# A quantised feed-forward stage: rows prepared one group earlier, another order of gates and products, half of one scaling on GpSimd

**Trace summary.** The page is one execution under the profiler, slowest core; times in us unless marked ns, Lnnn a source line. Parts: engine busy times, 40 slices in busy tenths (PEclk is TensorE's granted clock), DMA queues, the critical chain, the costliest instruction groups (busy, mean ns, idle before and its releaser), DMA issues.

```text
span 825.4 us, 14053 instructions
## 1 busy us (share of the span) xinstructions
PE 633.3 (77%) x3935; PEld 464.8 (56%) x3944; DVE 622.2 (75%) x1544; ACT 414.3 (50%) x698; POOL 210.0 (25%) x256
## 2 busy tenths in 40 slices
PE   5498489079999999677999999998525675567564
PEld 3386367057667766556888888887203343234333
DVE  5286368866566565786879888897598999899994
ACT  1243132032333333254647676667747976687664
POOL 6526364425544564200112222101000000000000
PEclk9599799689999999988989999999768887887797
DMA  8875345362112211330000000000000000000001
GB/s 324 278 280 174 103 142 170 107 221 60 54 56 71 64 51 36 96 114 1 1 0 0 0 0 0 0 1 2 4 0 0 27 13 13 25 25 13 13 26 52
DMA packets 30958, 53.99 MB, mean 65 GB/s; under 512 B 4974, under 2 KB 23807, under 8 KB 29761
## 3 DMA queue, kind: packets, MB, share of 16 engines
q1 hardware_dynamic: 24480, 39.02, 14.2%
q0 software_dynamic: 5568, 13.61, 4.7%
q10 hardware_dynamic: 864, 0.82, 0.3%
HBM read 39.38 MB, written 15.93 MB: 67 GB/s over the span
## 4 chain that ended last, share of the span: by engine, by line
PE 45%; DVE 25%; issue 13%; ACT 9%; another core or an unknown queue 3%; DMA 2%; SPq 2%; DVEq 1%; ACTq 0%; POOL 0%; POOLq 0%
PE quad L1146 9%; PE bank L1163 8%; PE quad L1095 5%; PE bank L1283 4%; PE quad L1267 3%; DVE hh L2191 2%; PE bank L1298 2%; DVE ctxs L1865 2%; PE quad L1154 2%; PE bank L1480 2%; DVE nS L2011 2%; DVE nM L2016 2%; DMA ctxs<-in_ctxT 2%; ACT x L772 2%
## 5 line engine op out<-in xcount | busy, mean ns | idle before, releaser
L1480 PE MATMUL bank<-dT,hqT 128*128 128x256 bf16 x256 | 53.2, 379 | 44.6 <-ACT hqT L992 44.6
L1146 PE MATMUL quad<-W1s,xts 128*128 x160 | 74.1, 603 | 0.1
L1163 PE MATMUL bank<-W2s,hidT 128*128 x320 | 72.5, 379 | 0.3 <-ACT hidT L724 0.3
L1163 PEld LDWEIGHTS bank<-W2s,hidT 128*128 128x128 f32 x320 | 60.0, 190 | 12.6 <-issue 5.3
L600 POOL TENSOR_TENSOR X<-fo,X 128x256 f32<-128x256 f32 (+1 forms) x32 | 21.8, 682 | 170.3 <-DVE fo L2033 156.5
L1480 PEld LDWEIGHTS bank<-dT,hqT 128*128 128x128 bf16 x256 | 32.1, 133 | 56.8 <-ACT hqT L992 47.2
L720 ACT ACTIVATE hid<-hid 128x512 f32<-128x512 f32 x40 | 25.3, 633 | 75.2 <-DVE hid L1770 75.2
L1283 PE MATMUL bank<-nVB,nPT 128*128 128x34 f32 x512 | 63.0, 279 | 0.0
L1283 PEld LDWEIGHTS bank<-nVB,nPT 128*128 128x128 f32 x512 | 59.6, 191 | 3.7
L549 POOL DMA_INDIRECT x_after_ffn<-row,niU x40 | 39.4, 984 | 69.5 <-DVE row L1782 51.9
L1770 DVE TENSOR_TENSOR hid<-quad,b1s 128x512 f32<-128x512 f32 x40 | 27.7, 691 | 34.1 <-PE quad L1146 26.6
(11 more groups left out here) (321 smaller groups left out, 1521.1 us busy)
## 6 DMA issues: line engine op xcount, KB each, us to landing
row<-rows_by_expert SPq DMA_DIRECT2D x38, 134.0 KB
W1s<-in_ctxO SPq DMA_DIRECT2D x4, 1024.0 KB, 7.8
ctxs<-in_ctxT SPq DMA_DIRECT2D x4, 1024.0 KB
W1s<-in_W SPq DMA_DIRECT2D x8, 512.0 KB
W2s<-in_W SPq DMA_DIRECT2D x8, 512.0 KB
out<-yo SPq DMA_DIRECT2D x16, 256.0 KB, 2.1
X<-x_after_ffn SPq DMA_DIRECT2D x7, 516.0 KB, 6.9
b1s<-in_b SPq DMA_DIRECT2D x1, 2048.0 KB
```

The source lines that it names most:

```text
L1146: ins = pe.matmul(bank[2 + u % 2][:], xt[:, u, c, :], W1s[:, bass.ds(ex, 1), c, :].rearrange("p o s -> p (o s)"), start=c == 0, stop=c == ...
L1163: ins = pe.matmul(bank[6 + u % 2][:, 0:D], hidT[:, u % 2, c, :], W2s[:, bass.ds(ex, 1), c, :].rearrange("p o s -> p (o s)"), start=c == 0, ...
L1480: ins = pe.matmul(bank[(1, 7)[u // 2]][:, (u % 2) * D:(u % 2 + 1) * D], hqT[:, u % 2, c, :], dT[:, c, :], start=c == 0, stop=c == FT - 1)
```

**Starting point.**

| what | value |
|---|---|
| median of three runs | 828.4 us (827.97 to 837.17) |
| profiled execution, its time | 827.16 us |
| its span | 825.4 us |
| busy share of the span | PE 77%, DVE 75%, ACT 50%, POOL 25% |
| 740 to 760 us, a stretch of 20 us in the stage | DVE busy 18.67 us, ACT 15.24, PE 12.19, POOL 0.00, granted TensorE clock 0.74 |

**Computes.**

```python
def fake_quant_nvfp4(x, global_scale):
    xb = x.reshape(sh[:-1] + (sh[-1] // BLOCK, BLOCK))
    amax = jnp.max(jnp.abs(xb), axis=-1, keepdims=True)
    sc = jnp.clip(amax / FP4_MAX * global_scale, 0.0, FP8_MAX)
    sc8 = sc.astype(jnp.float8_e4m3fn).astype(jnp.float32)
    dq = sc8 / global_scale
    safe_dq = jnp.where(dq == 0.0, 1.0, dq)
    a = jnp.clip(jnp.abs(xb) / safe_dq, 0.0, FP4_MAX)
    q = jnp.sign(xb) * _FP4_VALS[jnp.digitize(a, _FP4_MIDS)]
    return (q * dq).reshape(sh)

gate_out = nvfp4_linear(x, gate_w, s_in[0])
up_out = nvfp4_linear(x, up_w, s_in[0])
hidden = jax.nn.silu(gate_out) * up_out
return nvfp4_linear(hidden, down_w, s_in_down[0])
...
x = x + _L1_ffn_ref(_layernorm(x, axis=-1), ...)
```

**Change tried.**

- Rows of group g+2, not g+1, are quantised during group g; those of group 1 before the first group. The maxima of hidden values and rows no longer go through one `block_scales` pass but through two (256 and 64 wide instead of 320).
- `hidden_scaled(1)`, the division of the second pair (128x2048), moves from VectorE to GpSimd, in all 8 groups. GpSimd starts when VectorE has quantised the first pair, and VectorE waits for it (`s_vp`) before the third product.
- TensorE issues gate of two tiles and up of one before it turns the first pair of hidden values; the second up, the third gate, two downs, the fourth gate and the last two ups follow behind that in this order. Before, all four tiles' gates and ups came first, alternating, and then all turning and downs.
- ScalarE and VectorE take a matching order; both results of the group before are written after the first product.

```diff
--- before.py
+++ after.py
...
         s_dst, s_dsd, s_xq, s_xqT, s_xqe, s_gm, s_um, s_sil, s_hq, s_hT, s_hTe, s_dn, s_y = [
             sem(n) for n in ("s_dst", "s_dsd", "s_xq", "s_xqT", "s_xqe", "s_gm", "s_um", "s_sil", "s_hq", "s_hT", "s_hTe",
                              "s_dn", "s_y")]
+        s_iv, s_vp = sem("s_iv"), sem("s_vp")
         s_h, s_gs, s_nm2, s_x4 = sem("s_h"), sem("s_gs"), sem("s_nm2"), sem("s_x4")
         s_ax, s_ah, s_vx, s_vh, s_fx, s_fh = [sem(n) for n in ("s_ax", "s_ah", "s_vx", "s_vh", "s_fx", "s_fh")]
         s_out = sem2("s_out")
@@ -639,6 +641,18 @@
                 for k in range(1, SLOTS):
                     weight_scaled(k)
 
+            for g in range(NTILE // 4):
+                if g < NTILE // 4 - 1:
+                    pool.wait_ge(s_hq, 2 * g + 1)
+                else:
+                    pool.wait_ge(s_iv, 1)
+                if g:
+                    pool.wait_ge(s_fh, 2 * g)
+                pool.sem_inc(s_idle, 1)
+                inv = inv4[:, NBX + NBH // 2:NBX + NBH].rearrange("p (t b) -> p t b", t=2)
+                pool.tensor_tensor(wraw[:, 1, :].rearrange("p (t k b) -> p t k b", t=2, k=BLOCK),
+                                   hh[1][:].rearrange("p (t k b) -> p t k b", t=2, k=BLOCK),
+                                   inv.unsqueeze(2).broadcast_to([P, 2, BLOCK, inv.shape[2]]), ALU.mult).then_inc(s_vp, 1)
 
         @block.scalar
         def _(act):
@@ -975,51 +989,56 @@
                                ACT.Abs).then_inc(s_ah, 1)
 
             def hidden_half(g, p):
-                act.wait_ge(s_vh, g * 2 + (p + 1))
+                act.wait_ge((s_vh, s_vp)[p], g + 1)
                 act.mul(hf[p][:], top(wraw[:, p, :]), ABOVE).then_inc(s_fh, 1)
-
-            x_out(0)
-            tile_norm(1)
-            act.wait_ge(s_cdone, 3)
-            for u in range(4):
-                silu(u, u, first=u < 2)
-                if u:
-                    hidden_size(u - 1, u - 1)
-            hidden_size(3, 3)
 
             def hidden_out(g, u):
                 act.wait_ge(s_hT, g * 4 + (u + 1))
                 act.copy(hqT[:, u % 2].rearrange("p c t -> p (c t)"), bank[(6, 0, 6, 6)[u]][:].bitcast(BF16)).then_inc(s_hTe, 1)
 
-            def group(i, first=False, last=False):
-                t = i * 4 + 4
-                rows_half(i + 1)
-                if not first:
-                    hidden_out(i - 1, 2)
-                hidden_half(i, 0)
-                if not first:
-                    hidden_out(i - 1, 3)
-                x_out(i + 1)
-                hidden_half(i, 1)
+            x_out(0)
+            act.wait_ge(s_cdone, 3)
+            silu(0, 0, first=True)
+            silu(1, 1, first=True)
+            hidden_size(0, 0)
+            tile_norm(1)
+            silu(2, 2)
+            hidden_size(1, 1)
+            silu(3, 3)
+            rows_half(1)
+            hidden_size(2, 2)
+            hidden_size(3, 3)
+
+            def group(g, later=True, rows=True):
+                t = g * 4 + 4
+                x_out(g + 1)
+                if later:
+                    hidden_out(g - 1, 2)
                 silu(t, 0)
+                if later:
+                    hidden_out(g - 1, 3)
+                if rows:
+                    tile_norm(g + 2)
                 silu(t + 1, 1)
+                hidden_half(g, 0)
+                hidden_out(g, 0)
+                hidden_out(g, 1)
+                silu(t + 2, 2)
                 hidden_size(t, 0)
-                silu(t + 2, 2)
+                hidden_half(g, 1)
+                silu(t + 3, 3)
                 hidden_size(t + 1, 1)
-                silu(t + 3, 3)
+                if rows:
+                    rows_half(g + 2)
                 hidden_size(t + 2, 2)
                 hidden_size(t + 3, 3)
-                if not last:
-                    tile_norm(i + 2)
-                hidden_out(i, 0)
-                hidden_out(i, 1)
 
             NGR = NTILE // 4
             act.wait_ge(s_nm2, 5)
-            group(0, first=True)
+            group(0, later=False)
             with act.Fori(0, NGR - 3) as i:
                 group(i + 1)
-            group(NGR - 2, last=True)
+            group(NGR - 2, rows=False)
             for p in range(2):
                 hidden_out(NGR - 2, 2 + p)
                 hidden_half(NGR - 1, p)
@@ -1481,32 +1500,41 @@
                                     start=c == 0, stop=c == FT - 1)
                 ins.then_inc(s_dn, 1)
 
-            def ahead(i):
-                pe.wait_ge(s_xqe, i + 2)
-                for u in range(4):
-                    gate(i * 4 + (4 + u), u)
-                    up(i * 4 + (4 + u), u)
-
-            def first_halves(i):
-                hidden_in(i, 0)
-                hidden_in(i, 1)
-                down(i, 0)
-                hidden_in(i, 2)
-                down(i, 1)
+            def group(g, later=True):
+                t = g * 4 + 4
+                x_in(g + 1)
+                if later:
+                    hidden_in(g - 1, 2)
+                pe.wait_ge(s_xqe, g + 2)
+                gate(t, 0)
+                up(t, 0)
+                if later:
+                    down(g - 1, 2, turn=True)
+                gate(t + 1, 1)
+                if later:
+                    down(g - 1, 3)
+                hidden_in(g, 0)
+                hidden_in(g, 1)
+                gate(t + 2, 2)
+                up(t + 1, 1)
+                down(g, 0)
+                down(g, 1)
+                gate(t + 3, 3)
+                up(t + 2, 2)
+                up(t + 3, 3)
 
             NGR = NTILE // 4
-            x_in(1)
-            ahead(0)
-            first_halves(0)
-            with pe.Fori(0, NGR - 2) as k:
-                down(k, 2, turn=True)
-                x_in(k + 2)
-                down(k, 3)
-                ahead(k + 1)
-                first_halves(k + 1)
+            group(0, later=False)
+            with pe.Fori(0, NGR - 2) as i:
+                group(i + 1)
+            hidden_in(NGR - 2, 2)
             down(NGR - 2, 2, turn=True)
             down(NGR - 2, 3)
-            first_halves(NGR - 1)
+            hidden_in(NGR - 1, 0)
+            hidden_in(NGR - 1, 1)
+            down(NGR - 1, 0)
+            hidden_in(NGR - 1, 2)
+            down(NGR - 1, 1)
             down(NGR - 1, 2, turn=True)
             down(NGR - 1, 3)
 
@@ -2198,16 +2226,15 @@
                     v.scalar_tensor_tensor(yo[:, k], bank[(1, 7)[k]][:].rearrange("p (t d) -> p t d", t=2), gmx[:, 10:11],
                                            X2[:, bass.ds(g * 4 + (2 * k + 1), 2), 0:D], ALU.mult, ALU.add).then_inc(s_y, 2)
 
-            def group(g, later):
+            def group(g, later=True, rows=True):
 
                 t = g * 4 + 4
                 hidden_sizes(g, st)
-                rows_sizes(g + 1, st)
-                block_scales(slice(0, NBX + NBH), st)
-                rows_scaled()
+                block_scales(hid_c, st)
                 hidden_scaled(0)
-                rows_quantised(g + 1, st)
-                hidden_scaled(1)
+                if rows:
+                    rows_sizes(g + 2, st)
+                    block_scales(rows_c, st)
                 v.wait_ge(s_fh, g * 2 + 1)
                 clamped(hf[0][:], st)
                 rounded(hf[0][:], st)
@@ -2215,30 +2242,40 @@
                     v.wait_ge(s_hT, g * 4)
                 hidden_quantised(0)
                 product(t, 0)
+                if later:
+                    results(g - 1)
+                product(t + 1, 1)
+                v.wait_ge(s_vp, g + 1)
+                product(t + 2, 2)
+                if rows:
+                    rows_scaled()
                 v.wait_ge(s_fh, g * 2 + 2)
                 clamped(hf[1][:], st)
-                if later:
-                    results(g - 1, (0,))
-                product(t + 1, 1)
                 rounded(hf[1][:], st)
-                product(t + 2, 2)
+                product(t + 3, 3)
                 hidden_quantised(1)
-                product(t + 3, 3)
-                if later:
-                    results(g - 1, (1,))
-
-            for u in range(4):
-                product(u, u)
-            group(0, False)
-            with v.Fori(0, NTILE // 4 - 2) as i:
-                st.enter(i, 19)
-                group(i + 1, True)
-                st.leave(NTILE // 4 - 2)
+                if rows:
+                    rows_quantised(g + 2, st)
+
+            product(0, 0)
+            product(1, 1)
+            rows_sizes(1, st)
+            block_scales(rows_c, st)
+            rows_scaled()
+            product(2, 2)
+            product(3, 3)
+            rows_quantised(1, st)
+            group(0, later=False)
+            with v.Fori(0, NTILE // 4 - 3) as i:
+                st.enter(i, 24)
+                group(i + 1)
+                st.leave(NTILE // 4 - 3)
+            group(NTILE // 4 - 2, rows=False)
             g = NTILE // 4 - 1
             hidden_sizes(g, st)
```

(7 more changed lines are left out.)

**Outcome.** New time over old: 1.0284, so slower.

| what | before | after |
|---|---|---|
| median | 830.06 us (10 runs, 826.48 to 837.17) | 855.51 us (10 runs, 849.42 to 863.46) |
| ratio | | 1.0284 (95% interval 1.0235 to 1.0334): slower |
| span of the profiled execution | 825.4 us | 859.0 us |
| busy VectorE / TensorE / ScalarE / GpSimd | 622.2 / 633.3 / 414.3 / 210.0 us | 611.8 / 642.1 / 417.0 / 248.1 us |

A forecast was written before the change was run, and what follows sets the result against it. VectorE was taken as the bound: 25.2 us of work plus waits of 1.6 and 2 to 3.7 us gave 28.8 to 30.5 us a group, 4 to 16 us more over seven, prologue perhaps 3; predicted 836 us, range 817 to 850.

The forecast's parts named there:

- VectorE's work falls from 26.3 to 25.2 us a group: Per group on VectorE: the second division leaves, saving 2.2 us, and splitting the scales costs 1.0 us more.
- GpSimd needs at most 4.2 us, covered by 4 us of other work: Second division on GpSimd: at most 4.2 us for 128x2048, beside two products and the results on VectorE; little wait.
- ScalarE's wait of 1.1 us at the rows' maxima and 0.5 us at the conversion: VectorE waits while ScalarE fits copies, silus, norm and absolute values ahead of the first pair's conversion: 1.1 and 0.5 us.
- A wait of 2 to 3.7 us before the third product: VectorE, with 4.0 us of work after quantising the first pair, waits 2 to 3.7 us for a late up matmul.
- The price behind it, 6.0 to 7.7 us: TensorE's time from the first pair's quantising to the third product's up: turning, gates, ups and two downs, 6.0 to 7.7 us.
- the price of TensorE's matmuls: On TensorE: turning 1.06 us, a gate or an up about 0.9 us each, downs 0.9 to 1.55 us each.
- A group takes 0.6 to 2.3 us more: Each group of the changed stage: 28.8 to 30.5 us, which is 0.6 to 2.3 us more than before.
- The prologue may add 3 us: Ahead of the groups: row maxima now wait for a later norm, which may add 3 us.
- The tail stays: End of the kernel: set by ScalarE and TensorE, so its time was to stay the same.
- The strongest way to the other side: TensorE holds full clock, only ScalarE's wait is left: group 26.6 us, kernel 817 us; faster by over 2% had chance 0.08.

**Why the prediction was right in direction and too low in size.**

The prediction was 836 us (817 to 850), most likely within 2% of the kernel before; the kernel took 855.5 us, 2.8% more and outside of the range. Its own sum, 4 to 16 us in the groups and 3 us ahead of them, gave 835 to 847 us, so that 836 was already the low end of it.

**Main cause.** The changed kernel is slower because the new order of work makes VectorE wait: for ScalarE's norm, and for up matmuls that stand behind turnings and downs on a TensorE that has just been idle and runs at half its clock. VectorE's busy time in seven groups fell from 180.2 to 166.8 us, its idle time rose from 15.6 to 48.9 us. With the norm moved to the end of the group before and two downs moved behind the third up, the kernel took 833.7 us, a ratio of 1.0026 (0.9987 to 1.0066) to the kernel before instead of 1.0284: these two places of the order decide. By the profile the seven groups take 19.9 us more than before the change, and the part ahead of them 7.3 us more.

- *VectorE's work falls from 26.3 to 25.2 us a group* was right in kind; it measured 25.5 us. The division went to GpSimd (2.28 us), and the scales were split into a 256-wide and a 64-wide pass. But the saving meets a wait: with the division back on VectorE the kernel took 858.3 us, level within the noise, and a group 0.6 us more, not 2.2.
- *GpSimd needs at most 4.2 us, covered by 4 us of other work* was a little low, it took 4.53 us in these groups, and that did not matter: the third product was released by TensorE, not by GpSimd.
- *ScalarE's wait of 1.1 us at the rows' maxima and 0.5 us at the conversion* was mis-sized. It measured 1.8 to 2.6 us at the maxima and 0.2 us at the conversion. The chain ahead of the norm holds a gate and an up, which would take 1.8 us at the prediction's 0.9 us for four matmuls, read from a stretch at full clock; there they follow 6.1 us in which TensorE stood still, broken only by two rounds of turning, and took 2.9 us (1.7 the gate, 1.2 the up, start to start). That this is what makes the norm late is read from the rows; no run filled that pause.
- *A wait of 2 to 3.7 us before the third product* was right as a mechanism. For the second and third product together it measured 3.2 us in the best groups (1.2 and 2.1 us), 3.65 us in the mean and 4.6 us in one, the top of the range and not its middle. (The price behind it, 6.0 to 7.7 us, adds up to 7.3 us at most with the figures given.)
- **The step that failed** is the price of TensorE's matmuls in both of these waits: they were taken at full clock, because before the change gates and ups ran so (granted clock 1.00), with turnings and downs ahead of them in the queue to take the slow start. Both waits together were to be 3.6 to 5.3 us a group and measured 6.0. The change puts a 7.2 us pause, and the slow start behind it, right ahead of the gate and the ups that VectorE waits for: granted clock 0.66 and below. With 28 unread matmuls in that pause and nothing else altered, the clock stayed at 1.00, the two waits for ups summed to 2.1 us, the low end of what was forecast, and the kernel took 844.8 us instead of 855.5.
- *A group takes 0.6 to 2.3 us more* therefore became 3.6 us (31.7 against 28.1, mean of five groups).
- *The prologue may add 3 us* failed too. The wait for the norm was 3.0 us, as forecast, but the part ahead of the groups grew by 7.3 us: the 5.5 us in which VectorE quantises one group's rows there were put at nothing. The last full group, which has no rows, gave back only 1.4 us, as VectorE waits 6.4 us there, against 1.7 us before. *The tail stays*: +0.2 us.
- *The strongest way to the other side, a TensorE that works all along at full clock*, was the right question with the wrong answer: its two pauses in a group grew from 6.0 and about 3 us to 6.1 and 7.2 us. Its 26.6 us a group is a slip for 26.8 (25.2 + 1.6). With the longer pause filled by unread matmuls, together with both moves, a group did take 26.8 us, with other waits than forecast, and the kernel 826.7 us, 0.8% faster than the kernel before, and not 817 us, as the longer prologue stays.

On the clock, the Trainium skill, TensorE: Matmul & The Clock Gate, section "What's actually happening", says that "the default state is throttled, and activity releases the throttle". The traces agree: a granted clock of 0.50 to 0.66 over the 4 us that follow the 7.2 us pause, 1.00 there when the pause is filled.

The move of the downs gave 8.6 us alone, that of the norm 3.6 us, which is within the noise, and both together 21.8 us, so the loss is not split between them here. Whether the clock would cost as much with the pause kept and only the up matmuls put ahead of the turning was not tried.

**What to carry to other kernels.**

Before work is taken off the busiest engine, follow what it waits for in the new order, instruction by instruction, on the other engines: each works through one fixed order here, and one job in the wrong place (here 3 us of norm, 2 us of downs) outweighs the 2 us that were saved. Work that is moved ahead of a loop is paid there in full, and given back at the loop's end only where the engine does not wait. Price a matmul with the clock of its new place, not of its old: if the engine pauses for some microseconds right ahead of it, take the slow rate from a row that follows such a pause. A move that gains less than its own wait may be limited by a second wait just behind it; test such moves together as well as alone.

**What the runs showed of the hardware.**

TensorE's pause cost more than expected, and the time until its clock is back differs from group to group: in the changed kernel the up behind the pause of 7.24 us, one gate further on, took 1.03 us in one group and 1.91 us in the next, behind a pause of the same 7.24 us (granted clock 0.66 and 0.50 in the 4 us from about the turning on), so that these groups took 31.0 and 32.5 us with the same instructions. Matmuls that nobody reads (27 recorded, 5.99 us) cost no time where the engine would have stood still, and brought the turning of the pair from 1.89 to 1.07 us. GpSimd's division beside VectorE's products left those at 746 ns each (744 before), and took 4.53 us itself. Beside VectorE's own division, in the last group, it took 6.56 us, 2.0 us more, while VectorE's stayed at 2.29 us; the last group showed 6.55 to 6.56 us in every run that had GpSimd's division. So GpSimd lost 2.0 us of the 2.2 us in which both engines divided, and none beside products; the tail of the kernel grew by no more than 0.2 us.
